# Attention scores as 64-row tiles, with interleaved query rows and the rest of the values in slots of their own

**Trace summary.** One profiled execution on the slowest core, in us unless ns is written; L12 is line 12 of the kernel. 1 busy time (PEld: TensorE's weight loads), 2 busy tenths in 40 slices (PEclk: granted clock), 3 DMA queues, 4 the chain that ended last, 5 costly groups with the idle time before them and its releaser, 6 DMA issues.

```text
span 568.3 us, 7827 instructions
## 1 busy us (share of the span) xinstructions
PE 505.9 (89%) x3032; PEld 375.8 (66%) x3032; DVE 397.6 (70%) x920; ACT 208.7 (37%) x341; POOL 64.5 (11%) x113
## 2 busy tenths in 40 slices
PE   2578865999999899999999999999999999999897
PEld 1345354855977387845977487746976497748697
DVE  4757465858879487958888487958887587925543
ACT  3233521363225612463326512463226413451230
POOL 2336002010110102010101002010201010010000
PEclk9965976999999999999999999999999999999898
DMA  8391044011802062112602171114502080200001
GB/s 294 49 226 39 1 81 68 2 50 45 106 0 76 8 114 30 40 49 66 84 0 77 38 99 14 50 39 82 69 1 76 1 112 1 77 1 1 1 38 37
DMA packets 13329, 31.86 MB, mean 56 GB/s; under 512 B 1732, under 2 KB 2572, under 8 KB 13164
## 3 DMA queue, kind: packets, MB, share of 16 engines
q1 hardware_dynamic: 6983, 14.63, 15.2%
q10 hardware_dynamic: 6309, 16.73, 11.0%
HBM read 14.31 MB, written 4.19 MB: 33 GB/s over the span
## 4 chain that ended last, share of the span: by engine, by line
PE 69%; DVE 16%; ACT 6%; DMA 5%; issue 3%; POOL 0%; SPq 0%; DVEq 0%; ACTq 0%
PE psF L1116 13%; PE psF L1164 13%; PE psX L1147 7%; PE psX L1218 5%; ACT probs L548 4%; DMA qT<-probs 4%; DVE max_t L762 4%; PE psX L1049 4%; PE psO L1232 3%; PE psO L1235 3%; PE psX L1032 2%; PE psF L1232 2%; DVE probs L687 2%; PE psF L1122 2%; PE psF L1235 2%
## 5 line engine op out<-in xcount | busy, mean ns | idle before, releaser
L762 DVE TENSOR_REDUCE max_t<-psX 128x4 fp32r<-128x616 f32 x128 | 99.2, 794 | 9.5 <-PE psX L1147 7.9
L548 ACT ACTIVATE probs<-psX 128x1024 f32<-128x1024 f32 x64 | 64.3, 1025 | 51.0 <-PE psX L1218 51.0
L1164 PE MATMUL psF<-w_hi,h_hi 128*128 128x284 f32 (+1 forms) x240 | 72.7, 303 | 0.0
L1147 PE MATMUL psX<-km,qT 96*128 96x308 f32 x256 | 64.7, 342 | 8.2 <-DMA qT<-probs 4.4
L1164 PE MATMUL psF<-w_lo,h_hi 128*128 128x284 f32 (+1 forms) x240 | 70.9, 296 | 0.0
L1164 PE MATMUL psF<-w_hi,h_lo 128*128 128x284 f32 (+1 forms) x240 | 70.8, 295 | 0.0
L1147 PEld LDWEIGHTS psX<-km,qT 96*128 96x128 f32 x256 | 48.2, 206 | 22.9 <-DVE max_t L762 9.7
L464 ACT ACTIVATE h_hi<-psF 128x512 fp32r<-128x512 f32 x59 | 34.3, 593 | 54.5 <-PE psF L1122 54.5
L1164 PEld LDWEIGHTS psF<-w_hi,h_hi 128*128 128x128 f32 x240 | 45.8, 191 | 4.9 <-issue 4.8
L1164 PEld LDWEIGHTS psF<-w_hi,h_lo 128*128 128x128 f32 x240 | 45.9, 191 | 0.1
L1164 PEld LDWEIGHTS psF<-w_lo,h_hi 128*128 128x128 f32 x240 | 45.7, 191 | 0.0
(11 more groups left out here) (175 smaller groups left out, 928.3 us busy)
## 6 DMA issues: line engine op xcount, KB each, us to landing
qT<-probs SPq DMA_DIRECT2D x32, 256.0 KB, 9.8
qT<-probs ACTq DMA_DIRECT2D x16, 256.0 KB, 8.1
x<-in_x_dram ACTq DMA_DIRECT2D x8, 512.0 KB, 3.3
x_ln<-in_x_dram ACTq DMA_DIRECT2D x7, 512.0 KB, 3.2
out_dram<-x ACTq DMA_DIRECT2D x7, 512.0 KB, 2.7
turn<-in_turns_dram SPq DMA_DIRECT2D x2, 512.0 KB, 10.1
heads_t<-in_w_dram SPq DMA_DIRECT2D x1, 1024.0 KB, 8.4
heads_t<-in_w_dram SPq DMA_DIRECT2D x1, 994.0 KB, 14.1
```

The lines of the kernel that those rows point to most:

```text
L548: nc.scalar.activation(dst, psX[:, 2 * (i % 2):2 * (i % 2) + 2, :], ACT.Exp).then_inc(sc_exp.sem, 1)
L762: V.tensor_reduce(max_t[:, k, half, :].rearrange("p (h g) -> p g h", h=2)[:, 2 * j:2 * j + 2, :], psX[:, 2 * j:2 * j + 2, 0:2 * S].rearran ...
L1147: ins = mm(psX[:, g % 4, 0:2 * S], qT[0:KS, g, tokens(k)], km[0:KS, g, :, :].rearrange("p h s -> p (h s)"), start=True, stop=True)
L1164: ins = mm(out_bank(d, k)[:, cs], a[:, m, tokens(k)], w[:, m, cs], start=m == 0 and i == 0, stop=m == HT - 1 and i == 2)
```

**Old kernel.**

| what | before |
|---|---|
| time, median of 3 | 569.35 us |
| the profiled execution: its time, its span | 570.09 us, 568.3 us |
| granted TensorE clock, mean | 0.953 |
| TensorE (PE) busy | 505.9 us (89%) |
| VectorE (DVE) busy | 397.6 us (70%) |
| ScalarE (ACT) busy | 208.7 us (37%) |
| chain that ended last: PE, DVE, ACT, DMA, issue | 69%, 16%, 6%, 5%, 3% |

**Reference program.**

```python
q = (query @ Wq.T + bq) * scaling          # query = layernorm(x)
k = key @ Wk.T + bk                        # key = value = ctx
v = value @ Wv.T + bv
q, k, v = (split_heads(t) for t in (q, k, v))
k = xpos_apply(k, downscale=True)          # rotation of pairs (2i, 2i+1)
q = xpos_apply(q, downscale=False)
attn_weights = softmax(einsum('btd,bsd->bts', q, k))
attn = einsum('bts,bsd->btd', attn_weights, v)
x = x + tanh(g_xattn) * (attn @ Wo.T + bo)
x = x + tanh(g_ffn) * ffn(layernorm(x))    # two layers with softmax-routed LoRA experts
```

**Modification.** The queries of a head get 64 partitions: row `64*h + 8*r + 2*t + s` holds dimension r, half s, part t (two high copies and the low part), row `64*h + 6` the maximum. The six DMAs write every eighth partition, and a seventh clears the two maximum rows. A score pair is two matmuls of 64 rows each on their own halves of the array, and so is each pair of the rest. Pieces of maximum scores use all 128 rows. The matmul of the rest of the values has a place of its own, ahead of the main values that add to the same bank. The heads of the values are reordered, transposes of x use banks 1 and 2 of psF in place of 0 and 1, and VectorE's transposes of the last two head groups both stand after the query rotation.

```diff
+        def q_dst(t, s):
+            return qT[2 * t + s::8, :, :].bitcast(F32)
...
                 for s in range(2):
                     sp.wait_ge(q_hi.sem, q_hi.at(c, s + 1))
-                    sp.dma_start(qT[16 * s:16 * s + 16, :, :].bitcast(F32),
-                                 probs[:, 4 + s, :]).then_inc(q_rows.sem, 16)
+                    sp.dma_start(q_dst(0, s), probs[:, 4 + s, :]).then_inc(q_rows.sem, 16)
+                sp.dma_start(qT[KM::HR, :, :].bitcast(F32), zero[:, :].bitcast(F32)).then_inc(q_rows.sem, 16)
                 for s in range(2):
                     sp.wait_ge(q_lo.sem, q_lo.at(c, s + 1))
-                    sp.dma_start(qT[32 + 16 * s:48 + 16 * s, :, :].bitcast(F32),
-                                 probs[:, s, :]).then_inc(q_rows.sem, 16)
+                    sp.dma_start(q_dst(1, s), probs[:, s, :]).then_inc(q_rows.sem, 16)
...
-                    head_blocks(d, 3)
-                    head_norm(d, 1)
-                    q_low(c)
-                    head_back(d, 1)
-                    head_low(d, 1)
+                    head_blocks(d, 2)
+                    head_blocks(d, 3)
+                    head_norm(d, 1)
+                    head_back(d, 1)
...
+                        q_low(c, (0,))
+                        head_low(d, 1)
+                        q_low(c, (1,))
...
-                    ins = mm(psX[:, g % 4, 0:2 * S], qT[0:KS, g, tokens(k)],
-                             km[0:KS, g, :, :].rearrange("p h s -> p (h s)"), start=True, stop=True)
+                    ins = mm(psX[:, g % 4, 0:2 * S].rearrange("p (h s) -> p h s", h=2), qT[:, g, tokens(k)],
+                             km[:, g, :, 0:S], start=True, stop=True)
...
-                        mm(o_ps, kr[:, g, :], qT[:, g, :], start=True, stop=False)
-                        ins = mm(o_ps, kr[:, g + 1, :], qT[:, g + 1, :], start=False, stop=True)
-                    else:
-                        ins = mm(o_ps, km[:, n // 2, j, 0:P], qT[:, n // 2, :], start=True, stop=True)
+                if kind == "rest":
+                    for k in range(4):
+                        for hh in range(2):
+                            rows = slice(HR * hh, HR * hh + HR)
+                            ins = mm(psX[:, 2 * (i % 2) + hh, :], kr[rows, n // 2, P * k:P * k + P], qT[rows, 2 * n + k, :],
+                                     start=k == 0, stop=k == 3)
+                else:
+                    for hh in range(2):
+                        rows = slice(HR * hh, HR * hh + HR)
+                        ins = mm(psX[:, 2 * (i % 2) + hh, :], km[rows, n // 2, hh, 0:P], qT[rows, n // 2, :],
+                                 start=True, stop=True)
...
                 mm(pv_bank(g), vr_sb[:, g, :], probs_r[:, g, :], start=True, stop=False)
-                for j in range(4):
-                    h = 4 * g + j
-                    ins = mm(pv_bank(g)[32 * j:32 * j + 32, :], v_sb[:, h, :], probs[:, h % 8, :], start=False, stop=True)
+
+            def values(c, part):
+
+                pe.wait_ge(sc_exp.sem, sc_exp.at(c, (3, 5, 8, 10)[part]))
+                for p in (2 * part, 2 * part + 1):
+                    for hh in range(2):
+                        g, j = 2 * (p // 4) + hh, (p + 2 * hh) % 4
+                        ins = mm(pv_bank(g)[32 * j:32 * j + 32, :], v_sb[:, 4 * g + j, :], probs[:, 2 * (p % 4) + hh, :],
+                                 start=False, stop=True)
...
+                scores(c, 2)
+                values_rest(c, 0, first, last)
+                scores(c, 3)
+                values_rest(c, 1, first, last)
+                scores(c, 4)
+                values(c, 0)
...
+                scores(c, 5)
+                scores(c, 6)
+                values(c, 1)
+                scores(c, 7)
...
+                scores(c, 8)
+                values_rest(c, 3, first, last)
+                scores(c, 9)
+                values_rest(c, 2, first, last)
+                values(c, 2)
...
                     project_q(c + 1, False)
-                values(c, 3, first, last)
+                values(c, 3)
```

More of the change, by code:

```diff
@@ L47 @@
 W2N = E + ZC
-KS = 96
-KA = KS + 2
+HR = 64
+KM = 6
 LR = 96
@@ L86, in build @@
         o_t = heads_t[:, :, :, :].rearrange("p (f g) c r -> p f g (c r)", g=2)
-        qT = sb("qT", [KA, NG, CH], F32R)
+        qT = sb("qT", [P, NG, CH], F32R)
         max_t = sb("max_t", [P, TT, 2, H // 2], F32R)
@@ L105, in build @@
         lora_sb = sb("lora_sb", [LR, HID + E], F32R)
-        km = sb("km", [KA, NG, 2, S], F32R)
-        kr = sb("kr", [KA, NG, P], F32R)
+        km = sb("km", [P, NG, 2, S], F32R)
+        kr = sb("kr", [P, 2, 5 * P], F32R)
         v_sb = sb("v_sb", [P, H, 32])
         vr_sb = sb("vr_sb", [P, NQ, P])
-        ks = sb("ks", [P, 2, NG, KA], F32R)
+        ks = sb("ks", [P, 2, NG, P], F32R)
+        zero = sb("zero", [2 * NG, CH], F32R)
         ctx_sb, k_rc, k_ev, k_rs = x_ln[:, 0:2, :], x_ln[:, 0:2, :], x_ln[:, 2:4, :], xn[:, 0:2, :]
@@ L144, in cols @@
             return tab[:, o - n:o]
-        cos_k = cols(4 * D).rearrange("p (a r) -> p a r", a=2)
-        sin_k = cols(4 * D).rearrange("p (a r) -> p a r", a=2)
+        cos_k = cols(2 * D).rearrange("p (a r) -> p a r", a=2)
+        sin_k = cols(2 * D).rearrange("p (a r) -> p a r", a=2)
         bk_b, bv_b, bo_b = cols(E), cols(E), cols(E)
@@ L200, in build @@
         q_ps, q_prod, q_rot = count("q_ps", 2), count("q_prod", 4), count("q_rot", 2)
-        q_hi, q_lo, q_rows = count("q_hi", 2), count("q_lo", 2), count("q_rows", 96)
+        q_zero = count("q_zero", 1)
+        q_hi, q_lo, q_rows = count("q_hi", 2), count("q_lo", 2), count("q_rows", 112)
         turn_loaded = count("turn_loaded", 16)
@@ L222, in build @@
         k_rot, k_split = count("k_rot", 4), count("k_split", 2)
-        km_ps, km_v, km_a = count("km_ps", 3), count("km_v", 4), count("km_a", 4)
+        km_ps, km_v, km_a = count("km_ps", 3), count("km_v", 4), count("km_a", 5)
         x_d = x.rearrange("b (u p k) e -> b u p k e", u=UB, k=TT)
@@ L289, in rows_of_maxima @@
                     for hh in range(2):
-                        sp.dma_start(qT[KS + hh:KS + hh + 1, 4 * f:4 * f + 4, :].bitcast(F32),
+                        sp.dma_start(qT[HR * hh + KM:HR * hh + KM + 1, 4 * f:4 * f + 4, :].bitcast(F32),
                                      max_f[4 * hh:4 * hh + 4, f, :].bitcast(F32)).then_inc(max_rows[f].sem, 16)
+            sp.wait_ge(q_zero.sem, 1)
             rows_of_queries(0)
@@ L361, in _ @@
             rstd(0, ln1_agg, ln1_eps, ln1_rstd, 0)
+            nc.gpsimd.memset(zero[:, :].bitcast(F32), 0.0)
+            nc.gpsimd.memset(qT[:, :, :].bitcast(F32), 0.0).then_inc(q_zero.sem, 1)
             stage_low("w1")
@@ L414, in xT_high @@
                 act.wait_ge(xT_ps.sem, xT_ps.at(c, 1))
-                copy(xT_hi[:, 0, :], psF[:, 0, :]).then_inc(xT_hi_a.sem, 1)
+                copy(xT_hi[:, 0, :], psF[:, 1, :]).then_inc(xT_hi_a.sem, 1)
             def x2T_high(d, bank=2):
@@ L424, in ctx_copy @@
                 act.wait_ge(ctxT_ps.sem, ctxT_ps.at(b))
[L425 removed]
+                copy(ctxT[:, :, :], psF[:, CTX_BANK[b > 0], 0:2 * S].rearrange("p (f s) -> p f s", f=FT)).then_inc(ctxT_s.sem, 1)
             def normalise(which, src, c, rstd, done, free, tiles=range(TT)):
@@ L438, in key_operands @@
                 for hh in range(2):
-                    copy(km[:, 4:8, hh, 0:P], psX[0:KA, 3, :].rearrange("p (g s) -> p g s", g=4),
-                         scale=mask[0:KA, hh:hh + 1]).then_inc(km_a.sem, 1)
+                    copy(km[:, 4:8, hh, 0:P], psX[:, 3, :].rearrange("p (g s) -> p g s", g=4),
+                         scale=mask[:, hh:hh + 1]).then_inc(km_a.sem, 1)
                 act.wait_ge(km_ps.sem, km_ps.at(b, 3))
[L442 to L447, removed]
+                rest = psO[:, 0:NG * 32].rearrange("p (g s) -> p g s", g=NG)[:, :, 0:SR]
+                diagonal = kr[:, :, :].rearrange("p r (c z) -> p r c z", z=P + 32)
+                halves_r = rest.rearrange("p (r c) s -> p r c s", r=2)
+                copy(diagonal[0:HR, :, :, 0:SR], halves_r[0:HR]).then_inc(km_a.sem, 1)
+                copy(diagonal[HR:P, :, 0:2, HR:HR + SR], halves_r[HR:P, :, 0:2]).then_inc(km_a.sem, 1)
+                copy(kr[HR:P, :, 2 * P:2 * P + 320].rearrange("p r (c z) -> p r c z", z=P + 32)[:, :, :, 0:SR],
+                     halves_r[HR:P, :, 2:4]).then_inc(km_a.sem, 1)
             def q_high(c, first):
@@ L457, in q_high @@
                     act.wait_ge(q_hi.sem, q_hi.at(c, s + 1))
-                    act.dma_start(qT[64 + 16 * s:80 + 16 * s, :, :].bitcast(F32),
-                                  probs[:, 4 + s, :]).then_inc(q_rows.sem, 16)
+                    if first and s == 0:
+                        act.wait_ge(q_zero.sem, 1)
+                    act.dma_start(q_dst(2, s), probs[:, 4 + s, :]).then_inc(q_rows.sem, 16)
             def relu(d, m):
@@ L694, in q_turn, with q_low @@
```

(169 more changed lines are left out.)

5 lines of the change are left out of this document (2 added, 3 removed).

**After the run.** Faster: a run takes 2.8% less time than it did.

The kernel after takes 552.46 us (median of 4, 552.0 to 553.13) against 569.44 us before: ratio 0.9716, 95% interval 0.9693 to 0.9738, 17.0 us faster.

A forecast was written before the change was run, and what follows sets the result against it. In the score sections neither engine was taken as full: exponentials wait behind 2.8 us of TensorE values and scores. Eight sections give about 22 us, 569 - 22 = 547; expected 548 us, 538 to 560 us 8 times in 10.

The forecast's parts named there:

- Values of 2.1 us and a pair of 0.67 us stand between two exponentials; apart, they hide behind exponentials: Score sections: 2.8 us of TensorE stand between exponentials of 1.03 us; separate rest slots leave about 1.1 us of values.
- A row-tiled pair falls from about 0.5 to about 0.27 us: Score pairs: two row tiles of 64 rows, if side by side, take about 0.27 us instead of about 0.5.
- From the second on, exponentials follow each other without a gap, and a section loses 2.5 to 3.5 us, 22 us in all: Score sections: exponentials almost without gap, next query projection about 3 us earlier; eight sections give about 22 us.
- Sections with context work lose 2.5 us, a little less than the others: Chunks beginning a batch or carrying context work: TensorE is fuller, so 2.5 us gained; in others 3 to 3.5.
- The extra head transpose is paid for by half of the low query part moving behind the output projection: VectorE before the output projection: one more transpose (about 0.7 us), half the low query part moves behind; earlier start kept.
- The strongest way to slower: strided row transfers that land later: Row DMAs: some 8 us more per transfer, against slack near 5, would cost every chunk 3 to 4 us: 575 us.
- 548 us in sum: Whole kernel: eight sections give about 22 us, 569 - 22 = 547 us; 548 us expected, 538 to 560.

**Why the time was as forecast and the sum was not.**

The forecast was 548 us (538 to 560), faster; 552.46 us was measured. A section is here the stretch from a chunk's first exponential to the next chunk's query products, a pair the two matmuls of a score step, a rest slot the place of one matmul of the rest of the values, and context work the projections of the next batch's context. The main cause of the gain is that the matmul of the rest of the values no longer stands in one place with the main values: this reordering alone, put into the kernel before, took 554.35 us against 569.68 us of the kernel before on that chip, 15 of the 17 us. The steps one by one:

- *Values of 2.1 us and a pair of 0.67 us stand between two exponentials; apart, they hide behind exponentials.* Right in the main. The main exponentials waited 51.0 us for scores before and 14.6 us after; 7.6 us of new wait went to the second rest exponential of each chunk.
- *A row-tiled pair falls from about 0.5 to about 0.27 us.* Wrong, and this is the term that was mis-sized; half of the gain had been put on it. It took 0.43 us, against 0.46 us for the pair as two full-array matmuls in the same order, and the full-array matmul behind it took 1.05 us instead of 0.86 us. With the row tiles undone the kernel took 551.81 us, the same within the intervals. The two tiles do run side by side: with every pair computed twice, two more of them added 0.24 us, not 0.43. What eats the gain is the entry to and the exit from the mode around so short a visit. Where a pair follows the eight tiles of a rest step directly, the chain gives it only 0.23 us (L1228 the tiles of the rest step, L1233 the pair):

```profile
365.78 1.13 PE psX L1228 x8
366.91 0.23 PE psX L1233 x2
```

  The Trainium skill (TensorEngine Tiling (Array Packing), Key Properties) says that changing the tiling mode drains TensorE and that tiles work independently; the 0.43 against 0.23 us and the 1.05 against 0.86 us agree with the first, the 0.24 us for two more tiles with the second.
- *From the second on, exponentials follow each other without a gap, and a section loses 2.5 to 3.5 us, 22 us in all.* Too much. Sections lost 1.1 us (with context work) to 2.0 us, only the first 3.05 us, and 13.9 us in all. The forecast took neither engine for full, but TensorE nearly was: its matmuls of scores and values waited for exponentials only 10.4 us in the whole run before, and 1.5 us after. A new order of the same work had little more than that to win, and the pairs, which should have brought the rest, gave nothing. These 8.9 us and seven times 0.61 us from an earlier start of the query products (next point) make 13.2 of the 13.9 us. After the change, rest slots of 1.05 us and pairs of 0.43 us are 1.48 us a step, more than an exponential of 1.03 us. The sum had a slip of its own: 2.5 us in the seven chunks that begin a batch or carry context work and 3 to 3.5 in the last are 20.5 to 21 us, not 22.
- *Sections with context work lose 2.5 us, a little less than the others.* Missed in size: 1.1 us. The forecast saw that TensorE is fuller there, but not how full it was already: in such a section of the kernel before only two exponentials of 1.03 us stood on the chain (at 375.64 and 382.05 us), in one without context work three whole ones and part of a fourth (1.03, 1.03, 1.03 and 0.34 us, between 310.98 and 323.92 us). By that reading the key projection of 1.84 us was filling a wait that the slots would have removed. From the first exponential to the next chunk's query projection on TensorE such a section lost 0.50 us (16.39 to 15.89), the others 1.35 us (14.80 to 13.45); in both, the query products follow that projection's start after 1.77 us in the place of 2.38, since VectorE has finished with the first head groups earlier.
- *The extra head transpose is paid for by half of the low query part moving behind the output projection.* True in the second chunks of a batch (9.15 to 8.68 us from query products to output projection). In those that begin a batch it is 12.07 to 12.67 us: the key transposes wait there for a head transpose that VectorE now does later.
- *The strongest way to slower: strided row transfers that land later.* The opposite came: about 7.2 us instead of 11.7 us for a chunk's rows. The slack before was also less than the 5 us of the forecast: the first maximum scores that need the rows started at 345.46 us, not at 349.1, and the last packet came at about 342.9. In steady state the transfers are on neither chain. In the first two chunks they were on the chain before (11.57 and 11.52 us) and no longer are. In the second that won nothing: from output projection to first exponential it is 37.04 us before and 37.01 us after. In the first chunk the first exponential comes 2.28 us earlier, but 1.04 us of that was there when the first query projection began (13.99 us against 15.03), ahead of any row: a GpSimd step of the first layer norm took 0.20 us in the place of 1.11. With the slots alone on the kernel before the first exponential came at 54.86 us, with the row tiles alone undone at 52.79 us, so this gain comes neither from the slots nor from the row tiles. What the transfers give of the other 1.24 us was not tried apart.
- *548 us in sum.* Within 4.5 us of the time, in part by luck, as the sections gave 13.9 us instead of 22: the two gains that no term held are the 2.28 us of the start and, in the profiled executions, 3.04 us of granted clock at the end, which the kernel before lost (0.72 and 0.57 in two stretches) and the kernel after did not. The kernel before with the slots alone lost some there too (0.86 in its last 43 us), so this part is not a gain of the change.

**What to carry to other kernels.**

When two engines hand banks back and forth, look at the longest uninterrupted run of work that one puts between two of the other's instructions: cutting it into pieces of about the partner's length gave nearly the whole gain here, at no work saved. Then add up how long the busier engine waits for its partner: a new order alone wins little more than that (10.4 us here, where 22 were counted). Two row tiles run side by side, but a visit of one pair between other array modes won nothing against the full array with a masked operand. Two more tiles in the same visit cost only 0.24 us, so several pairs in a row may win; that was not tried on useful work. Before counting a shorter section, ask which engine's work stands next at its end.

**What the runs showed of the hardware that was not expected.**

- The same 1.5 MB in six transfers of 2 KB rows moved at 133 GB/s to 16 neighbouring partitions each and at 230 GB/s to every eighth partition; queue q1, which SyncE issues to, took 15.2% of the engines' span before and 9.5% after, with 2% more packets. The Trainium skill (SBUF — State Buffer, Door 1: The DMA port swizzle) maps partitions to ports by bits 2 to 4 and 6 of their number; by that rule 16 neighbours reach 4 ports and 16 partitions of stride 8 reach 8, and the direction of the rates agrees. The placement was not changed by itself, so the cause is argued.
- A change of array mode has a price on both sides: a row-tiled pair 0.43 us where one behind other row tiles took 0.23, and the rest of the values on the full array 1.05 us behind a row-tiled pair and 0.86 us behind full-array work. It is not of row tiles alone: with the slots alone on the kernel before, a full-array pair took 0.66 us behind the 32-column tiles of the main values and 0.46 us behind full-array work.
- The granted clock in the last 39 to 43 us differed between kernels with the same work there: 0.90 before, 0.97 after, 0.86 with the slots alone on the kernel before. What decides it was not settled. Before, and with the slots alone:

```profile
526.00:568.30 42.30, 36.76 (x241) 32.34 (x239) 17.75 (x60) 9.35 (x21) 0.00 (x0) 0.90 0.07 26
```
```profile
510.00:553.30 43.30, 37.66 (x238) 33.05 (x236) 17.44 (x58) 8.99 (x21) 0.00 (x0) 0.86 0.07 25
```
